# Column-group convolutions from staged input, a new table of the order of work, and two layernorms normalised by ScalarE, in a Mamba-and-MLP block

## The chip, the cores and the metric

The kernel runs on one core of one Trainium2 chip. The metric is the device time of one launch in microseconds (us). The core has five engines that run their own instruction queues and meet at semaphores: TensorE (PE in the profile, with its weight loads as PEld), VectorE (DVE), ScalarE (ACT), GpSimd (POOL) and SyncE (SP), which here only issues transfers (DMA) from one queue. TensorE reads SBUF and writes PSUM; all data is fp32.

## The reference, cut to what matters

The input `u` is 8 x 512 x 256. For each of the 8 batches:

```python
x = x + layernorm(attn(layernorm(x)))        # attn: a bidirectional selective scan (Mamba)
x = x + layernorm(ffn(layernorm(x)))         # ffn: silu(x Wg) * (x Wu) Wd, int weights / 127

# attn, for r in (forward, backward in time):
x_in, z = split(x @ in_proj.T)               # 512 channels each
xc = silu(causal_conv4(x_in) + b)            # one 4-tap filter for each channel
dt, B, C = split(xc @ x_proj.T)              # 64 + 16 + 16
dt = softplus(dt @ dt_w.T + dt_b)
h = exp(dt * A) * h + dt * xc * B            # 512 channels x 16 states, over 512 times
y = sum_n h[n] * C[n] + D * xc
out = ((y_fwd + y_bwd) * silu(z)) @ out_proj.T
```

The layernorms have no weights: `(x - mean) / sqrt(var + 1e-5)`.

## The kernel before, in words

A batch is worked in 32 steps: 16 states of the forward scan, then 16 of the backward. A step has four slots, one for each tile of 128 channels (`j`) and also one for each tile of 128 times (`t`). So a batch has 128 slots. In each step

- ScalarE makes four decay tiles `exp(dt * A)` (L547), into a ring of four PSUM banks, one for each slot;
- POOL makes two double tiles of `drive = dt * x * B` (L487), B coming by a broadcast DMA (L407);
- DVE runs two scans of two tiles each (L802), at slots 0 and 2;
- PE transposes the states of the step before, tile of time by tile of time (L654), into two PSUM banks `h_t`;
- DVE multiplies three of the four tiles by C and adds them up (L826); the fourth (t = 1) goes by ScalarE (`h_scaled`, L561) and POOL (L506).

Everything else of a batch is fitted in between as *pieces*: the tail of the batch before (TAIL: gating, output projection, both later layernorms, the MLP) and the head of the batch after (NEXT: layernorm, transposes `x_t`, `in_proj`, convolutions, `x_proj` (dt, B and C), `dt_fwd`, and the terms with D, `d_term`). All products of pieces go through two PSUM banks in turn (`banks`, one for each *fill*), and the bank of a fill is free when ScalarE or DVE has read the fill before the last.

`place` puts the pieces at slots once, when the program is built, from the tables `LATER_ORDER`, `WORK` (units of PE work), `PAIR_WORK` (units allowed for each two slots) and `LAGS` (how many slots after PE's piece each other engine has its part). The last and first batches use the same lists without NEXT or TAIL (`ENDING`, `STARTING`). All engines run their lists strictly in order, so a piece that waits holds up the steady work behind it: on PE the transposes, on ScalarE the decays, on DVE the scans.

The places that the change touches:

- ScalarE switches between three function tables: exp (decays, layernorm), softplus (`dt_*`), silu (`conv_*`, `z`, `gate_proj`). Each piece that needs another one is a detour of two table loads (L533, L601, L631, L635) and the work between.
- A convolution of 128 channels is four accumulating 128x128 by 128x512 products (`conv_diag`, diagonal matrices that DVE makes at the start, L763) over the shifted, padded input `wide` in SBUF. `conv_fwd` of batch i+1 is in steps 20 to 24 of batch i, `conv_bwd` in steps 25 to 30.
- The two layernorms of inputs, `norm_in` (ahead of `x_t`) and `norm_x1` (ahead of `x1_t`): DVE makes mean and variance (`moments`), ScalarE makes `rstd` by ln and exp (`rstd_of`), and DVE subtracts and multiplies (`normalise`, four 128x256 instructions, L860).

## Time and profile before

| what | value |
|---|---|
| median of three runs | 2051.81 us (2050.97 to 2052.47) |
| the profiled execution's own time | 2052.22 us |
| its span, first to last instruction | 2050.4 us |
| busy: DVE, POOL, PE, ACT | 90%, 78%, 77%, 67% |
| mean granted clock of TensorE | 0.883 of full |
| first scan of batches 1 to 8 at | 50.1, 277.8, 522.1, 767.9, 1013.7, 1259.5, 1505.2, 1751.0 us |
| last scan starts at | 1980.9 us |
| table loads on ScalarE | 267 |

The page gives the busy share of each engine; none of them waits for anything outside of the core except at the start. The third to seventh batches take 245.7 or 245.8 us each, so one of them can be looked at for all. From the start of a scan to the start of the second next one is one step.

### The profile page before, as it was taken

The numbers are of one execution on the slowest core, as the hardware profiler recorded it, in microseconds if no ns is written. First come the engines' busy times: TensorE is split into PE (matmuls) and PEld (weight loads), VectorE is DVE, ScalarE is ACT, GpSimd is POOL, SyncE is SP. The second block draws the span as 40 slices with busy tenths as digits, with TensorE's granted clock in tenths as the row PEclk, the third lists the DMA queues.
The fourth block names the chain that finished last, engine by engine and source line by source line (L and its number), as shares of the span: only waits on it lengthen the run. The fifth ranks groups of instructions, "written<-read, shape, count | busy, mean of one in ns | idle before, by whom it ended". The sixth has DMA issues, their size and how long they took to land. (4 is left out here: it accounts for less than half of the span.)

```text
span 2050.4 us, 23519 instructions
## 1 busy us (share of the span) xinstructions
PE 1577.8 (77%) x6976; PEld 1008.3 (49%) x6976; DVE 1836.2 (90%) x1879; ACT 1372.4 (67%) x1976; POOL 1590.6 (78%) x844
## 2 busy tenths in 40 slices
PE   7778677787867878778777887778877787868567
PEld 3454454454645445454553545445454454645454
DVE  4999899998989989899898998999898998988982
ACT  3777747758667685767857677685866768666531
POOL 1988887788868887688876888778887888878950
PEclk9989778999988999899988999899998999989558
DMA  3111111010201111111110111101111011101100
GB/s 118 57 33 41 31 57 37 32 52 28 67 27 41 42 47 47 29 39 47 47 42 29 49 37 57 37 26 50 29 57 38 31 52 32 52 31 37 47 21 11
DMA packets 55568, 86.42 MB, mean 42 GB/s; under 512 B 7954, under 2 KB 21522, under 8 KB 55444
## 3 DMA queue, kind: packets, MB, share of 16 engines
q1 hardware_dynamic: 55444, 84.92, 13.7%
q8 instruction: 59, 0.97, 0.2%
q14 instruction: 65, 0.53, 0.1%
HBM read 80.18 MB, written 4.72 MB: 41 GB/s over the span
## 5 line engine op out<-in xcount | busy, mean ns | idle before, releaser
L487 POOL TENSOR_TENSOR drive<-dtx,b_wide 128x1024 f32<-128x1024 f32 x512 | 1205.8, 2360 | 242.7 <-DVE h L802 241.6
L802 DVE TENSOR_TENSOR_SCAN h<-decay,drive 128x1024 f32<-128x1024 f32 x512 | 1166.6, 2279 | 59.1 <-issue 54.4
L654 PE MATMUL h_t<-ident,h 128*128 128x128 f32 x4096 | 636.4, 301 | 314.3 <-DVE acc L826 289.7
L547 ACT ACTIVATE decay<-dt,a_neg 128x511 f32<-128x511 f32 x1024 | 661.3, 681 | 290.2 <-DVE h L802 287.3
L654 PEld LDWEIGHTS h_t<-ident,h 128*128 128x128 f32 x4096 | 516.0, 155 | 606.5 <-DVE h L802 449.9
L826 DVE SCALAR_TENSOR_TENSOR acc<-h_t,c_nat,acc 128x512 f32<-128x512 f32 x765 | 538.1, 730 | 46.6 <-PE h_t L654 41.3
L506 POOL TENSOR_TENSOR acc<-acc,h_scaled 128x512 f32<-128x512 f32 x255 | 324.3, 1272 | 11.4 <-ACT h_scaled L561 11.3
L561 ACT ACTIVATE h_scaled<-h_t,c_nat 128x512 f32<-128x512 f32 x256 | 174.6, 682 | 226.4 <-PE h_t L654 208.7
L694 PE MATMUL banks<-wide,conv_diag 128*128 128x512 f32 x512 | 248.9, 606 | 25.5 <-ACT dt L624 18.8
L533 ACT ACT_TABLE_LOAD x183 | 234.8, 1283 | 3.2
L518 POOL TENSOR_TENSOR dtx<-dt,xc 128x512 f32<-128x512 f32 x64 | 80.8, 1268 | 142.5 <-ACT dt L624 142.5
L694 PE MATMUL banks<-normed_t,w_up 128*128 128x512 f32 x192 | 118.7, 741 | 42.1 <-ACT wide L635 28.9
L694 PE MATMUL banks<-normed_t,w_in 128*128 128x512 f32 x256 | 144.0, 672 | 4.0 <-ACT proj L606 2.8
L694 PEld LDWEIGHTS banks<-wide,conv_diag 128*128 128x128 f32 x512 | 88.1, 192 | 104.5 <-issue 63.7
L694 PE MATMUL banks<-normed_t,w_gate 128*128 128x512 f32 x192 | 105.6, 668 | 15.0 <-ACT normed_t L591 10.3
L694 PE MATMUL banks<-w_down,wide 128*128 128x256 f32 x384 | 103.1, 420 | 0.9 <-DVE wide L918 0.9
L694 PE MATMUL banks<-proj,w_dt 97*128 97x512 f32 x128 | 80.7, 730 | 14.3 <-ACT wide L635 10.1
L694 PEld LDWEIGHTS banks<-w_down,wide 128*128 128x128 f32 x384 | 79.5, 217 | 13.3 <-issue 1.9
L918 DVE SCALAR_TENSOR_TENSOR wide<-banks,wide 128x512 f32<-128x512 f32 x48 | 32.9, 686 | 57.1 <-PE banks L694 56.6
L694 PEld LDWEIGHTS banks<-normed_t,w_up 128*128 128x128 f32 x192 | 38.4, 222 | 81.8 <-ACT wide L635 33.9
L694 PE MATMUL banks<-skip_diag,xc 128*128 128x128 f32 x512 | 70.5, 296 | 9.7 <-ACT xc L601 8.8
L694 PE MATMUL banks<-w_out,wide 128*128 128x256 f32 x256 | 71.7, 434 | 4.4 <-DVE wide L888 4.3
(75 smaller groups left out, 922.7 us busy)
## 6 DMA issues: line engine op xcount, KB each, us to landing
b_wide<-b_rows SPq DMA_DIRECT2D x256, 256.0 KB, 3.2
x<-in_u SPq DMA_DIRECT2D x16, 512.0 KB, 5.1
out<-x SPq DMA_DIRECT2D x16, 256.0 KB, 2.2
w_in<-in_in_proj_w SPq DMA_DIRECT2D x1, 1024.0 KB, 6.2
acc<-in_w_gate SPq DMA_DIRECT2D x1, 768.0 KB, 5.5
acc<-in_w_up SPq DMA_DIRECT2D x1, 768.0 KB, 7.0
...
```

The costliest lines, as they stand in the source:

```text
L487: pool.tensor_tensor(drive[:, at:at + 2, :], dtx[:, r, j:j + 2, :], b_wide[:, step % B_RING, :].unsqueeze(1).broadcast_to([P, 2, L]), ALU. ...
L506: pool.tensor_tensor(summed, summed, h_scaled[:, (STEPS * row.index() + step) % SCALED, :], ALU.add).then_inc(pool_acc_made, 1)
L518: pool.tensor_tensor(dtx[:, r, arg, :], dt[:, r, arg, :], xc[:, r, arg, :], ALU.mult).then_inc(dtx_made, 1)
L533: act.preload_act_table_set(TABLES[which])
L547: act.activation(decay[:, slot % RING, lo:lo + L - 1], dt[:, r, j, lo:lo + L - 1], ACT.Exp, scale=a_neg[:, r, j, n:n + 1]).then_inc(decay_ ...
L561: act.activation(h_scaled[:, (STEPS * row.index() + step) % SCALED, :], h_t[:, ON_POOL % 2, :], ACT.Copy, scale=c_nat[:, row.parity, r, ON ...
L654: last = pe.transpose(h_t[:, number % 2, j * P:(j + 1) * P], h[:, step % 2, j, t * P:(t + 1) * P], ident[:, :])
L694: last = pe.matmul(into, *pairs[k], start=(k == 0), stop=(k == len(pairs) - 1))
L802: dve.tensor_tensor_scan(pair(h[:, step % 2], j), pair(decay, bank), pair(drive, slot % DRIVES), 0.0, ALU.mult, ALU.add).then_inc(scan_mad ...
L826: dve.scalar_tensor_tensor(out=summed, in0=h_t[:, number % 2, :], scalar=c, in1=summed, op0=ALU.mult, op1=ALU.add).then_inc(acc_made, 1)
L918: dve.scalar_tensor_tensor(out=hidden[:, arg, :], in0=BANK(f), scalar=SCALE * SCALE, in1=hidden[:, arg, :], op0=ALU.mult, op1=ALU.mult).th ...
```

## The change: what it does

Three things:

1. **Convolution.** The input of the convolution is no longer taken from a padded tile in SBUF. ScalarE writes each `in_proj` tile into `x` (two tiles at a time), SP stores it to DRAM (`x_rows`, with three zeros on either side), and loads it back with four DMAs so that 32 channels x 4 shifts fill the 128 partitions (`x_taps`). One product with a 128x32 matrix (`conv_taps`) then does all four taps of 32 channels, and the four products of a tile write to four column groups, that is partitions 0, 32, 64 and 96 of the bank. There are four products for each tile as before, but they are independent and 32 columns wide. DVE makes `conv_taps` with 8 small instructions in place of 32.
2. **The table.** The convolution counts as 1 unit and not 4; `PAIR_WORK` is 1.75 and not 2; a new kind of piece `x_load` has gaps of its own; both directions of the convolution of a tile come in one pair, read by ScalarE in one detour; `dt_*` pieces stand at least four slots apart; `dt_bwd` and `out_proj` come earlier, and ScalarE's parts stand 2 slots after PE's and not 4.
3. **The layernorms.** `normalise` moves from DVE to ScalarE: from `rstd` it makes `-rstd` (one instruction), `shift = -mean * rstd` (four of one column) and then `x * rstd + shift` (four of 128x256), each with scale and shift from a column in SBUF.

The core of the diff:

```diff
-PAIR_WORK = 2.0
+PAIR_WORK = 1.75
-DT_GAP = 0
-NORM_GAP = {"norm_x1": (2, 3), "norm_in": (4, 3)}
+DT_GAP = 4
+NORM_GAP = {"norm_x1": (2, 5), "norm_in": (4, 5)}
...
-        "conv_fwd": (4, 4), "conv_bwd": (4, 4), "x_proj": (4, 4), "c_t": (.5, 1), "d_term": (2, 2)}
+        "conv_fwd": (1, 1), "conv_bwd": (1, 1), "x_proj": (4, 4), "c_t": (.5, 1), "d_term": (2, 2)}
...
-    "act": {"": (4, {"conv_bwd": 2, "norm_x1": 2, "x_t": 2, "conv_fwd": 2, "z": 2})},
+    "act": {"": (2, {"norm_x1": 4, "norm_in": 4, "x_t": 2, "conv_fwd": 2, "z": 2, "in_proj": 2})},
...
-PAIRED |= {("conv_fwd", j, NEXT): ("conv_fwd", j + 1, NEXT) for j in range(0, J, 2)}
-PAIRED |= {("conv_bwd", j, HERE): ("conv_bwd", j + 1, HERE) for j in range(0, J, 2)}
+PAIRED |= {("conv_fwd", j, NEXT): ("conv_bwd", j, NEXT) for j in range(J)}
...
+            def load_taps(row, j):
+                sp.wait_ge(x_rows_stored[j], row.count(16, 16))
+                for k in range(D_CONV):
+                    sp.dma_start(x_taps[k * CH:(k + 1) * CH, j % 2, :, :],
+                                 x_rows[row.parity, j, :, k:k + L + PAD].rearrange("(g c) t -> c g t", c=CH)).then_inc(x_taps_loaded[j % 2], 16)
...
+                if name == "in_proj":
+                    emptied(sp, row, ("in_proj", arg))
+                    sp.dma_start(x_rows[row.parity, arg, :, PAD:PAD + L], x_in[:, arg % 2, :]).then_inc(x_rows_stored[arg], 16)
+                if name == "x_load":
...
+                    if arg >= 2:
+                        sp.wait_ge(bank_filled, Fill(row, "conv_bwd", arg - 2).filled())
+                    load_taps(row, arg)
...
+            def normalise(kind, count, src, into):
+                act.wait_ge(ln[kind]["rstd"], count)
+                act.activation(minus_rstds[:, :], rstds[kind][:, :], ACT.Copy, scale=-1.0).then_inc(ln[kind]["minus"], 1)
+                act.wait_ge(ln[kind]["minus"], count)
+                for t in range(T):
+                    last = act.activation(shifts[kind][:, t:t + 1], mean_vars[kind][:, t, 0:1], ACT.Copy, scale=minus_rstds[:, t:t + 1])
+                last.then_inc(ln[kind]["shift"], 1)
+                act.wait_ge(ln[kind]["shift"], count)
+                for t in range(T):
+                    last = act.activation(into(t), src(t), ACT.Identity, scale=rstds[kind][:, t:t + 1], bias=shifts[kind][:, t:t + 1])
+                last.then_inc(ln[kind]["normed"], 1)
...
-                    taps = wide[:, arg * (L + PAD):(arg + 1) * (L + PAD) + PAD]
-                    last = products([(conv_diag[:, 0, arg, tap, :], taps[:, tap:tap + L]) if name == "conv_fwd" else
-                                     (conv_diag[:, 1, arg, tap, :], taps[:, 2 * PAD - tap:2 * PAD - tap + L])
-                                     for tap in range(D_CONV)], span=share(D_CONV))
+                    r = int(name == "conv_bwd")
+                    pe.wait_ge(x_taps_loaded[arg % 2], row.count(16 * D_CONV * J // 2, 16 * D_CONV * (arg // 2 + 1)))
+                    for g in range(GROUPS):
+                        last = pe.matmul(banks[g * CH:(g + 1) * CH, f.bank, :], conv_taps[:, r, arg, g, :], x_taps[:, arg % 2, g, r * PAD:r * PAD + L],
+                                         start=True, stop=True)
```

How the table moves the work of a middle batch, at three places. On ScalarE in steps 5 to 7, where `norm_x1` falls, before (`log_var_x` and `rstd_x` are the layernorm's parts, `z` the gate of the scan):

```order
L547 ACTIVATE decay<-dt,a_neg 128x511 x2
L561 ACTIVATE h_scaled<-h_t,c_nat 128x512
L547 ACTIVATE decay<-dt,a_neg 128x511 x4
L561 ACTIVATE h_scaled<-h_t,c_nat 128x512
L576 ACTIVATE log_var_attn<-mean_var_attn,eps 128x2
L578 ACTIVATE rstd_attn<-log_var_attn 128x2
L576 ACTIVATE log_var_x<-mean_var_x,eps 128x4
L578 ACTIVATE rstd_x<-log_var_x 128x4
L547 ACTIVATE decay<-dt,a_neg 128x511 x2
L631 ACT_TABLE_LOAD
L631 ACTIVATE z<-banks 128x512 x2
L533 ACT_TABLE_LOAD
```

and changed:

```order
L590 ACTIVATE decay<-dt,a_neg 128x511 x2
L604 ACTIVATE h_scaled<-h_t,c_nat 128x512
L619 ACTIVATE log_var_x<-mean_var_x,eps 128x4
L621 ACTIVATE rstd_x<-log_var_x 128x4
L626 ACTIVATE minus_rstds<-rstd_x 128x4
L629 ACTIVATE shift_x<-mean_var_x,minus_rstds 128x1 x4
L633 ACTIVATE hidden<-x,shift_x,rstd_x 128x256 x4
L590 ACTIVATE decay<-dt,a_neg 128x511 x2
L691 ACT_TABLE_LOAD
L691 ACTIVATE z<-banks 128x512 x2
L576 ACT_TABLE_LOAD
L590 ACTIVATE decay<-dt,a_neg 128x511 x2
```

The layernorm's part is now ten instructions and stands half a step behind a `dt` detour and directly ahead of a `z` detour; `out_proj`'s parts (`attn`) stand one and two steps earlier, and a second `dt` detour follows `z`.

On ScalarE from step 26 on, where the head of the next batch ends, before (`dt`: `dt_fwd`, `xc`: `conv_bwd`):

```order
L533 ACT_TABLE_LOAD
L624 ACTIVATE dt<-banks 128x512
L601 ACT_TABLE_LOAD
L601 ACTIVATE xc<-banks,b_conv 128x512
L533 ACT_TABLE_LOAD
L547 ACTIVATE decay<-dt,a_neg 128x511 x4
L561 ACTIVATE h_scaled<-h_t,c_nat 128x512
L601 ACT_TABLE_LOAD
L601 ACTIVATE xc<-banks,b_conv 128x512
L533 ACT_TABLE_LOAD
L547 ACTIVATE decay<-dt,a_neg 128x511 x4
L561 ACTIVATE h_scaled<-h_t,c_nat 128x512
```

and changed (`proj`: `x_proj`, `acc`: `d_term`):

```order
L666 ACTIVATE proj<-banks 96x512
L590 ACTIVATE decay<-dt,a_neg 128x511 x2
L576 ACT_TABLE_LOAD
L684 ACTIVATE dt<-banks 128x512
L576 ACT_TABLE_LOAD
L590 ACTIVATE decay<-dt,a_neg 128x511 x2
L604 ACTIVATE h_scaled<-h_t,c_nat 128x512
L676 ACTIVATE acc<-banks 128x512
L590 ACTIVATE decay<-dt,a_neg 128x511 x2
L576 ACT_TABLE_LOAD
L684 ACTIVATE dt<-banks 128x512
L576 ACT_TABLE_LOAD
```

Before, six detours for `conv_bwd` and `dt_fwd` (13 table loads) stand in steps 26 to 30, behind two for `conv_fwd` in steps 22 and 24; two of them have only one pair of decays between them. Changed, four detours with two `xc` each stand in steps 22 to 25 (four decays and `h_scaled` between them) and four with one `dt` in steps 27 to 30.

On PE in steps 21 to 23, before (`conv_diag`: a convolution's product; `h_t`: the transposes of the scan):

```order
L694 MATMUL banks<-normed_t,w_in 128x512
L694 MATMUL banks<-wide,conv_diag 128x512
L654 MATMUL h_t<-ident,h 128x128 x8
L694 MATMUL banks<-wide,conv_diag 128x512 x2
L654 MATMUL h_t<-ident,h 128x128 x8
L694 MATMUL banks<-wide,conv_diag 128x512 x2
```

and changed (`x_taps,conv_taps`: the new product, 8 for the two directions of one tile):

```order
L754 MATMUL banks<-normed_t,w_in 128x512 x2
L714 MATMUL h_t<-ident,h 128x128 x8
L772 MATMUL banks<-x_taps,conv_taps 32x512 x8
L714 MATMUL h_t<-ident,h 128x128 x16
L772 MATMUL banks<-x_taps,conv_taps 32x512 x8
```

The products of four slots stand in one, ahead of the transposes of slots 2 and 3 of the step.

## Rows read from the trace of the kernel before

**Rows 1.** The page: busy time by engine, granted clock in 40 slices.

```profile
PE 1577.8 (77%) x6976; PEld 1008.3 (49%) x6976; DVE 1836.2 (90%) x1879; ACT 1372.4 (67%) x1976; POOL 1590.6 (78%) x844
PEclk9989778999988999899988999899998999989558
```

**Rows 2.** Waits of DVE: for whom, us in total, times, longest.

```profile
DVE wide L918 <- PE banks L694: 56.6, 16, 11.3
DVE h L802 <- issue: 54.4, 36, 2.6
DVE acc L826 <- PE h_t L654: 41.3, 28, 3.6
```

**Rows 3.** Nine late steps: length, busy PE PEld DVE ACT POOL, clock, DMA.

```profile
1920.98:1978.02 57.04, 34.92 (x146) 28.22 (x145) 57.04 (x46) 29.58 (x46) 50.51 (x26) 0.50 0.11 38
```

**Rows 4.** The same columns, the fifth batch in six stretches.

```profile
1013.73:1049.93 36.20, 29.52 (x161) 21.48 (x160) 35.96 (x37) 19.68 (x32) 29.26 (x16) 0.92 0.17 53
1049.93:1074.93 25.00, 17.94 (x85) 12.86 (x84) 24.88 (x36) 16.87 (x28) 17.84 (x10) 0.84 0.10 32
1074.93:1095.81 20.88, 16.60 (x57) 8.98 (x56) 14.06 (x13) 13.88 (x19) 14.39 (x8) 0.78 0.09 26
1095.81:1143.22 47.41, 36.04 (x155) 20.76 (x154) 46.62 (x50) 37.08 (x50) 37.05 (x21) 0.93 0.11 34
1143.22:1185.53 42.31, 36.46 (x162) 24.56 (x160) 41.45 (x45) 22.86 (x39) 36.13 (x20) 0.88 0.17 50
1185.53:1259.47 73.94, 56.22 (x264) 33.63 (x263) 64.23 (x52) 63.20 (x84) 64.14 (x35) 0.97 0.14 44
```

**Rows 5.** DVE in order of time, steps 8 and 9 of that batch.

```profile
1082.59 1.41 DVE L826 SCALAR_TENSOR_TENSOR acc<-h_t,c_nat,acc 128x512 f32<-128x512 f32 x2 [2.53 <-PE h_t L654]
...
1091.13 0.69 DVE L918 SCALAR_TENSOR_TENSOR wide<-banks,wide 128x512 f32<-128x512 f32 x1 [4.29 <-PE banks L694]
```

**Rows 6.** Groups by line: busy us, mean ns, idle before, releasers.

```profile
L547 ACT ACTIVATE decay<-dt,a_neg 128x511 f32<-128x511 f32 x1024 | 661.3, 681 | 290.2 <-DVE h L802 287.3
L533 ACT ACT_TABLE_LOAD x183 | 234.8, 1283 | 3.2
L694 PE MATMUL banks<-wide,conv_diag 128*128 128x512 f32 x512 | 248.9, 606 | 25.5 <-ACT dt L624 18.8 <-ACT xc L601 2.9 <-ACT wide L594 2.8
L601 ACT ACTIVATE xc<-banks,b_conv 128x512 f32<-128x512 f32 x64 | 42.2, 686 | 11.0 <-PE banks L694 10.5
L624 ACT ACTIVATE dt<-banks 128x512 f32<-128x512 f32 x64 | 37.5, 597 | 4.5 <-PE banks L694 4.0
L860 DVE TENSOR_SCALAR x<-x,mean_var_in,rstd_in 128x256 f32<-128x256 f32 x32 | 28.0, 934 | 0.6 <-ACT rstd_in L578 0.6
L860 DVE TENSOR_SCALAR wide<-x,mean_var_x,rstd_x 128x256 f32<-128x256 f32 x32 | 18.2, 629 | 0.6 <-ACT rstd_x L578 0.6
L578 ACT ACTIVATE rstd_x<-log_var_x 128x4 f32<-128x4 f32 x8 | 1.6, 205 | 0.3
```

**Rows 7.** In order of time, steps 22 (ACT, DVE) and 29.

```profile
1187.19 1.28 ACT L601 ACT_TABLE_LOAD   x1
...
1192.45 2.29 DVE L802 TENSOR_TENSOR_SCAN h<-decay,drive 128x1024 f32<-128x1024 f32 x1 [0.44 <-issue]
...
1241.35 2.29 DVE L802 TENSOR_TENSOR_SCAN h<-decay,drive 128x1024 f32<-128x1024 f32 x1 [2.63 <-issue]
```

**Rows 8.** In order of time, the start: convolutions, first projection evacuated.

```profile
27.96 7.03 PE L694 MATMUL banks<-wide,conv_diag 128*128 128x512 f32 x16
...
39.50 0.59 ACT L606 ACTIVATE proj<-banks 96x512 f32<-96x512 f32 x1 [3.78 <-PE banks L694]
```

**Rows 9.** DVE in order of time: first scan; normalisation at the end.

```profile
50.09 2.29 DVE L802 TENSOR_TENSOR_SCAN h<-decay,drive 128x1024 f32<-128x1024 f32 x1 [1.53 <-POOL drive L487]
...
2005.68 1.38 DVE L860 TENSOR_SCALAR wide<-x,mean_var_x,rstd_x 128x256 f32<-128x256 f32 x4 [0.60 <-ACT rstd_x L578]
```

**Rows 10.** DMA issue: count, KB each, us from issue to landing.

```profile
out<-x SPq DMA_DIRECT2D x16, 256.0 KB, 2.2
```

117 lines of the change are left out of this document (74 added, 43 removed).

## The prediction

> **What bounds the kernel now.** I read the page first. DVE is busy 90% of the span, POOL 78%, PE 77%, ACT 67%; TensorE's granted clock hovers between its two levels and falls late [rows 1]. So DVE is near its bound, and 214 us of its span are idle. Its waits come next: 57 us for PE at the MLP's product (L918), 54 us ahead of a scan with no releaser named, 41 us for PE's transposes [rows 2]. The reader is to see that none of them is long; they come again in each batch.
>
> Then I cut the fifth batch into stretches of steps. The measure is the nine late steps of the last batch, which have no fills: 57.04 us, all of it DVE busy, at half clock (1.2 GHz), with PE busy for 34.9 and ACT for 29.6 us [rows 3]. So a bare step is 6.34 us and belongs to DVE; it asks 3.3 us of ACT; half clock costs it nothing. A batch of 32 bare steps is 202.8 us; the fifth takes 245.7 (the sum of the six stretches [rows 4]). The other 42.9 us are 24.4 us of DVE work for pieces (227.2 busy less 202.8) and 18.5 us of idle time. The idle time is in two places: 6.8 us in steps 8 and 9, 9.7 us in steps 22 to 31 (third and last stretch [rows 4]).
>
> Why DVE waits there: in steps 22 to 31 ACT is busy for 63.2 of 73.9 us. A detour of ACT for two `conv_fwd` is two table loads of 1.28 and two reads of about 0.65, 3.9 us [rows 6]. It starts behind `h_scaled`, at 1187.19 and so 1.6 us into the step [rows 7], and the next two decays need 1.3 us more, so the next step's scan can start at 6.8 and not at 6.34. Indeed it starts at 1192.45 behind 0.44 us of idle time. In step 29 a detour stands one pair of decays behind another, and the scan waits 2.63 us [rows 7]. So the rule that I use is: **a lone detour of up to 3.8 us is free, one of 3.9 us costs 0.5, and detours one pair apart cost nearly their full sum above the slack.** In steps 8 and 9, DVE waits 2.53 us for transposes queued behind the gate product at a clock of 0.78 on average, and 4.29 us for `up_proj` [rows 5], whose bank ACT frees only with a detour that stands two slots later in its list than DVE's read.
>
> **The change, part by part.** By stretch of a middle batch, before to changed:
>
> *DVE's normalising goes.* Four instructions of 0.934 us and four of 0.629 [rows 6]: 3.7 and 2.5 us. DVE is idle for 0.1 us in steps 5 to 7 and for 0.8 in 10 to 15 [rows 4], so DVE gains both unless ACT is late. The 0.934 is more than twice what the same kind of instruction takes with POOL idle (1.38 us for four at the end [rows 9]).
>
> *ACT's normalising comes.* Nine instructions for each layernorm: five tiny ones, bounded below by the 0.205 us of a 128x4 [rows 6], above by 0.3; four of 128x256 with scale and bias columns, between 0.205 and the 0.686 of a 128x512 with a bias column [rows 6]. That is 1.8 to 4.2 us; I take 0.23 and 0.45, together 3.0, and with the 0.5 for ln and exp and some gaps 3.7 us for the piece.
>
> - Steps 0 to 4: DVE busy 36.0, and `out_proj` 1 with the statistics of `norm_x1` move in from steps 5 to 7. There they are what is left of 24.9 less 19.0 (three bare steps) less 2.5, so 3.4. Changed 39.4, before 36.2: **+3.2**.
> - Steps 5 to 7: DVE has nothing extra, but ACT has 9.8 us of its steady work, `dt` 3.16, the layernorm 3.7, `z` 3.8, `dt` 3.16, `z` 3.8, together 27.4. It comes in about 1.9 us ahead (the decays of a pair, 1.3 us, can be made while the pair before is scanned, 3.2 us): 25.5. Before 25.0: **+0.5**. Here the removed DVE work buys nothing: ACT takes its place.
> - Steps 8 and 9: `up_proj` moves behind the read that frees its bank, and `up_proj` 1 into step 10, so the 4.29 us wait goes. 13.4 of DVE work and 1.0 of idle: 14.4, before 20.9: **-6.5**. What is late next is the gate product at half clock, for which I leave the 1.0.
> - Steps 10 to 15: busy 46.6, less 3.7, plus 0.65 for `up_proj` 1, plus 1.9 in step 12, where ACT's gate detour (3.8) and layernorm (3.7) stand one pair apart: 45.5, before 47.4: **-1.9**.
> - Steps 16 to 21: busy 41.45; 41.5, before 42.3: **-0.8**.
> - Steps 22 to 31: busy 64.2; four detours of 3.9 us in a row at 0.5 each, those with one `dt` (3.16 to 3.8) free: 66.2, before 73.9: **-7.7**.
>
> The sum is 232.5 us, or -13.2. POOL has 198.8 us of work in a batch, summed over the stretches [rows 4], and stays hidden. This accounting is blind to waits for the two banks and for half clock. Made for the kernel before it would miss the waits of steps 8 and 9 and half of those in 26 to 30, so I give back 2.2 us: **-11 for a middle batch**, six of them -66.
>
> *The convolution on PE.* No row shows column groups. Now a tile is eight records (two to a product) at 0.44 us each, 16 in 7.03 us [rows 8], so 3.5 us. Changed it has as many of the same 512 columns. If the four groups run beside each other a tile takes 0.9; if the second record of one group runs with the first of the next, 2.2; if they run one by one, 3.5. Bounds are 0.9 and 3.5 us; I take 1.5, nearer the low end. Two tiles come between PE's transposes 1 and 2, where it has from 0.6 to about 4.0 us of a step before DVE's next sum is late: 3.0 us fit.
>
> Outside the sum: the Trainium skill ("TensorE: Matmul & The Clock Gate", Measured speedup vs the span model) gives 2.38 times for three column groups of 32 by 512, in estimate 1.2 to 1.5 us a tile here. The same skill ("TensorEngine Tiling (Array Packing)", Key Properties) speaks against the change in one thing: a change of tiling mode drains TensorE. Eight such changes a batch fall on the four places above; no row here shows the price of one.
>
> *The way through DRAM.* `x_taps` needs one store and four loads for each tile. The nearest landing is 2.2 us for 256 KB [rows 10], so about 5 us with the issues, and the table leaves 11 slots, some 17 us. Hidden in a middle batch; if that cover fails PE waits with the transposes behind it. SP's loads of B queue behind these, for up to 4 us of PE's pace, and are issued two steps ahead: nothing.
>
> *The start.* The first scan is at 50.09 and the first projection is read at 39.50 [rows 8, 9]. Added: the layernorm on ACT, +2; store and load twice in series (two buffers), about 5 each, where eight tiles of convolution stand instead of four; taken off: 2 us for each of four tiles, and DVE's 24 fewer small instructions, which were under PE's work. Together **+5** (from 0, to +18 if a tile is 3.5 us).
>
> *The first batch* has the head of the next in it (-7.7, and -3.7 +1.9 for `norm_in`), and `conv_bwd` has left its steps 0 to 5 (-2.5): **-12**. *The last batch* keeps steps 0 to 9 (-2.8) and a thinner 10 to 15: **-5**. *The end*: DVE's 1.38 us [rows 9] becomes ACT's 3.5 or so and nothing covers it: **+2.5**.
>
> **Sum**: 5 - 12 - 66 - 5 + 2.5 = -75.5. The profiled execution took 2052.2 us, 1.8 more than its span, 0.4 more than the median of the runs. 2052.2 - 75.5 = 1976.7; I say **1976 us**.
>
> **The rivals.**
>
> *The column groups run one by one* (slower). A tile is 3.5 us, two are 7.0 in a gap of 3.4. PE reaches its transposes 2 and 3 at 7.6, DVE's sums end at 9.4, so steps 22 to 25 take 9.4 and not 6.85: +10 for each of seven batches, +70, and +13 more at the start. 1976 + 83 = 2059, 0.3% slower than before. It decides from 2.2 us a tile upwards. For it: every product in the trace goes by its columns, and no row shows two at once. Against: the four are independent and write to partitions of their own.
>
> *ACT and the half clock bound more than I see.* If the layernorm's piece is 5.0 us and not 3.7 (tiny instructions that wait for each other by semaphore), that is 2.6 a batch. The change takes PE work out of steps 20 to 30, and the clock falls where PE is idle more: steps 8 and 9 show 0.78 and 2.53 us of waiting for it [rows 4, 5]. One more such place is 2.5 us. Together +5 for each of seven batches: 1976 + 35 = 2011.
>
> *The table does more than I see.* If the waits that I gave back (2.2 a batch) do not come and the start costs nothing: 1976 - 15 - 5 = 1956.
>
> *The staged input is late.* Landing twice as slow as its neighbours would still be within 17 us; at worst the start, +5.
>
> **How the numbers follow.** The forecast with its own spread of 10 us either side 0.58, the lower rival 0.12, the ACT and clock rival 0.18, one by one 0.12. The range has 8 in 10 between 1945 and 2020; it leaves out column groups one by one. A measurement of this kernel tells 0.2% (4 us) from no change. Faster is all but the last rival and a little of the third: 0.86; within 0.2% 0.03; slower 0.11.
>
> **What would show each step.** The middle batches at 235 us from first scan to first scan; no L860 on DVE and ACT's part about 3.5 us; DVE's long idle times in steps 6 and 7 just behind `z` and `dt` detours; 0.5 us of idle time behind each `conv` detour and none of 2.5; the wait for PE at the MLP's product near zero; eight records of a convolution in 1 to 2 us; PE never waiting for `x_taps` but at the start; the first scan at 55. Wrong would be: convolution tiles of 3.5 us; middle batches over 240; or a new releaser (a DMA) among PE's longest waits.

## The result

| | changed | before | predicted |
|---|---|---|---|
| median of the runs, us | 1985.09 (4 runs, 1981.89 to 1986.45) | 2051.39 (4 runs, 2050.44 to 2052.47) | 1976 (1945 to 2020) |
| ratio to before, 95% interval | 0.9674 (0.9658 to 0.9691) | | 0.963 |
| the profiled execution: own time, span, us | 1986.45, 1984.7 | 2052.2, 2050.4 | |
| mean granted clock | 0.878 | 0.883 | |

The change makes the kernel 3.3% faster, and the time is within the range. The sum was -75.5 us and the profiled executions differ by 65.8, so it misses by 9.7. The single terms miss by more, in both directions: the start and the first batch came out 25.9 us worse than forecast, the middle and last batches 16.1 us better. That the total lies this near is in part luck:

| term | predicted, us | measured, us | in the trace |
|---|---|---|---|
| start, to the first scan | +5 | **+26.4** | 50.1 to 76.5 |
| first batch | -12 | -7.5 | 227.7 to 220.2 |
| six middle batches | -66 | **-76.4** | 245.5 to 232.8 on average |
| last batch, to its last scan | -5 | -10.7 | 229.9 to 219.2 |
| end | +2.5 | +2.5 | 69.6 to 72.0 |

(The measured terms are the distances between the starts of DVE's scans in order of time; unrounded they add up to -65.8. Each is read from one profiled execution.)

The page of the changed kernel, busy time by engine, and DMA bytes (before: [rows 1]):

```profile
PE 1426.5 (72%) x6976; PEld 912.0 (46%) x6976; DVE 1788.8 (90%) x1792; ACT 1397.8 (70%) x2109; POOL 1589.2 (80%) x840
...
DMA packets 81585, 128.65 MB, mean 65 GB/s; under 512 B 13490, under 2 KB 27058, under 8 KB 81460
```

PE has lost 151 us of work though it issues as many instructions, DVE 47, and ACT has gained 25. DVE is still at 90%, of a shorter span.

Waits of DVE in the changed kernel (for whom, us in total, times, longest; before: [rows 2]):

```profile
DVE h L869 <- issue: 77.1, 67, 4.9
DVE decay L859 <- ACT decay L590: 42.9, 2, 42.3
DVE hidden L975 <- PE banks L754: 28.1, 11, 14.0
...
DVE acc L893 <- PE h_t L714: 2.9, 6, 1.3
```

The two waits for PE, 56.6 and 41.3 us before, are now 28.1 and 2.9; half of the 28.1 is one wait of the last batch. The wait ahead of a scan has grown from 54.4 to 77.1. The view names no releaser for it; in the fifth batch each of these waits in steps 22 to 30 ends within 0.1 us of the end of ACT's second decay. The second row is new in size: 42.3 us ahead of the first scan.

The fifth batch in the six stretches of [rows 4] (length, busy PE PEld DVE ACT POOL, clock, DMA share, GB/s):

```profile
995.44:1035.65 40.21, 31.38 (x173) 24.91 (x173) 39.55 (x53) 24.38 (x37) 34.12 (x18) 0.88 0.15 49
1035.65:1058.29 22.64, 16.16 (x68) 9.33 (x67) 19.26 (x17) 22.34 (x38) 17.48 (x10) 0.88 0.11 31
1058.29:1072.53 14.24, 12.11 (x56) 7.69 (x55) 13.46 (x11) 11.03 (x18) 12.87 (x7) 0.88 0.12 38
1072.53:1115.51 42.98, 30.66 (x139) 16.68 (x137) 42.84 (x46) 34.87 (x55) 35.88 (x20) 1.00 0.12 38
1115.51:1157.31 41.80, 32.73 (x156) 22.09 (x157) 41.62 (x45) 20.85 (x36) 35.39 (x19) 0.92 0.46 113
1157.31:1227.74 70.43, 50.32 (x288) 29.46 (x287) 64.08 (x52) 63.43 (x86) 62.95 (x35) 0.89 0.32 85
```

| steps | before | predicted | measured |
|---|---|---|---|
| 0 to 4 | 36.2 | 39.4 | 40.2 |
| 5 to 7 | 25.0 | 25.5 | **22.6** |
| 8, 9 | 20.9 | 14.4 | 14.2 |
| 10 to 15 | 47.4 | 45.5 | **43.0** |
| 16 to 21 | 42.3 | 41.5 | 41.8 |
| 22 to 31 | 73.9 | 66.2 | **70.4** |
| batch | 245.7 | 232.5 (235 with what was given back) | 232.3 |

The sum of the stretches was met to 0.2 us, by three misses that cancel.

The convolution, one of the two open prices (PE in order of time, steps 22 and 23: start, us, instructions; the new product is L772):

```profile
1158.54 1.92 PE L772 MATMUL banks<-x_taps,conv_taps 128*32 128x512 f32 x16
...
1164.70 3.29 PE L772 MATMUL banks<-x_taps,conv_taps 128*32 128x512 f32 x16
```

Sixteen records are two tiles. They take 1.92 us at full clock, 0.9 for a tile and some overlap of the ends, where before one took 3.5 [rows 8]: the four groups run fully side by side. In the records four products start within 0.02 us of each other. The second row is the same work in a stretch with a granted clock of 0.57, 1.65 us a tile.

The layernorm on ACT, the other open price (start of the kernel):

```profile
6.44 0.30 ACT L619 ACTIVATE log_var_in<-mean_var_in,eps 128x4 f32<-128x4 f32 x1 [3.58 <-DVE mean_var_in L920]
...
7.24 0.85 ACT L629 ACTIVATE shift_in<-mean_var_in,minus_rstds 128x1 f32<-128x1 f32 x4
8.13 2.07 ACT L633 ACTIVATE x<-x,shift_in,rstd_in 128x256 f32<-128x256 f32 x4
```

From 6.44 to 10.20 it is 3.76 us, against 3.7 taken.

The start, SP's issues and PE (start, us, count):

```profile
13.81 6.59 SPq L493 DMA_DIRECT2D x_rows<-x  x4
20.44 1.48 SPq L467 DMA_DIRECT2D x_rows<-x  x2
25.85 3.87 SPq L453 DMA_DIRECT2D x_taps<-x_rows  x8
29.77 0.93 SPq L467 DMA_DIRECT2D x_rows<-x  x2
38.60 4.19 SPq L453 DMA_DIRECT2D x_taps<-x_rows  x8
...
32.80 3.64 PE L772 MATMUL banks<-x_taps,conv_taps 128*32 128x512 f32 x16 [10.57 <-DMA x_taps<-x_rows]
...
45.89 3.64 PE L772 MATMUL banks<-x_taps,conv_taps 128*32 128x512 f32 x16 [4.88 <-DMA x_taps<-x_rows]
50.79 1.94 PE L772 MATMUL banks<-x_taps,conv_taps 128*32 128x512 f32 x8 [1.26 <-DMA x_taps<-x_rows]
53.52 5.97 PE L754 MATMUL banks<-xc,w_xproj 128*96 128x512 f32 x8 [0.80 <-ACT xc L661]
```

The convolutions are cheap, and each waits for its `x_taps`. Four things are in a row on SP: four stores of the edges, 6.6 us to issue; the stores of tiles 0 and 1, that ACT had ready at 17.5 and 19.4; their loads; and the stores of tiles 2 and 3 behind those loads. The first projection (last row) begins 17.7 us later than before, where it began at 35.82 and took 3.65 us; from there to the first scan it is 23.0 us instead of 14.3. A load of a tile is four DMAs:

```profile
x_taps<-x_rows SPq DMA_DIRECT2D x128, 257.5 KB, 5.6
```

So a tile is 1.03 MB, and each of its four transfers lands 5.6 us after its issue (median of all batches). The prediction had 2.2 us, from one transfer of 256 KB [rows 10].

### The profile page after: what moved, and what is told of

Same layout as the page of the kernel before. It is cut to its first block and busy times, and to the rows that moved or that the text cites. A ratio compares the mean times of both kernels' runs of the same rounds, so it can differ in the third digit from the quotient of the medians.

```text
span 1984.7 us, 23836 instructions
## 1 busy us (share of the span) xinstructions
PE 1426.5 (72%) x6976; PEld 912.0 (46%) x6976; DVE 1788.8 (90%) x1792; ACT 1397.8 (70%) x2109; POOL 1589.2 (80%) x840
## 5 line engine op out<-in xcount | busy, mean ns | idle before, releaser
L869 DVE TENSOR_TENSOR_SCAN h<-decay,drive 128x1024 f32<-128x1024 f32 x512 | 1168.3, 2282 | 85.4 <-issue 77.1
L714 PE MATMUL h_t<-ident,h 128*128 128x128 f32 x4096 | 672.3, 307 | 505.0 <-DVE acc L893 460.1
L754 PE MATMUL banks<-w_down,hidden 128*128 128x256 f32 x384 | 94.1, 385 | 0.9 <-DVE hidden L975 0.9
L772 PE MATMUL banks<-x_taps,conv_taps 128*32 128x512 f32 x512 | 81.4, 764 | 17.6 <-DMA x_taps<-x_rows 17.6
L754 PE MATMUL banks<-normed_t,w_up 128*128 128x512 f32 x192 | 92.9, 603 | 0.4
L754 PE MATMUL banks<-skip_diag,xc 128*128 128x128 f32 x512 | 77.1, 304 | 1.2 <-ACT c_nat L671 1.2
L754 PEld LDWEIGHTS banks<-skip_diag,xc 128*128 128x128 f32 x512 | 73.1, 220 | 6.5 <-issue 6.5
L754 PEld LDWEIGHTS banks<-normed_t,w_in 128*128 128x128 f32 x256 | 53.4, 230 | 44.7 <-issue 39.7
L754 PEld LDWEIGHTS banks<-w_down,hidden 128*128 128x128 f32 x384 | 69.6, 193 | 9.0 <-issue 1.7
L754 PE MATMUL banks<-proj,w_dt 97*128 97x512 f32 x128 | 69.1, 624 | 3.7 <-ACT z L691 2.0
L754 PE MATMUL banks<-w_out,hidden 128*128 128x256 f32 x256 | 64.5, 400 | 0.9 <-DVE hidden L947 0.9
L754 PE MATMUL banks<-xc,w_xproj 128*96 128x512 f32 x128 | 63.2, 612 | 0.8 <-ACT xc L661 0.8
```

The source lines that it names most:

```text
L714: last = pe.transpose(h_t[:, number % 2, j * P:(j + 1) * P], h[:, step % 2, j, t * P:(t + 1) * P], ident[:, :])
L754: last = pe.matmul(into, *pairs[k], start=(k == 0), stop=(k == len(pairs) - 1))
L772: last = pe.matmul(banks[g * CH:(g + 1) * CH, f.bank, :], conv_taps[:, r, arg, g, :], x_taps[:, arg % 2, g, r * PAD:r * PAD + L], start=Tr ...
L869: dve.tensor_tensor_scan(pair(h[:, step % 2], j), pair(decay, bank), pair(drive, slot % DRIVES), 0.0, ALU.mult, ALU.add).then_inc(scan_mad ...
```

## The experiments

### Which part brings what

**The changed kernel with the layernorms back on DVE.** The table keeps its gaps of five slots; ACT's part, which is then only `rstd`, stands 2 slots behind PE's and not 4.

```diff
-    "act": {"": (2, {"norm_x1": 4, "norm_in": 4, "x_t": 2, ...
+    "act": {"": (2, {"norm_x1": 2, "norm_in": 2, "x_t": 2, ...
...
-            def normalise(kind, count, src, into):      # ScalarE
+            def normalise(kind, count, src, into):      # VectorE, as before
```

> The changed kernel with both input layernorms normalised by VectorE again (four 128x256 instructions each); everything else, the table included, stays. My theory: both steps count. In steps 5 to 7 ScalarE's detours leave 3.4 us of idle time a batch and VectorE's 2.5 us would fill it: about -1 a batch. In steps 10 to 15 VectorE is busy and its 3.7 us come on top. So +2.8 a batch, +20 over seven, less 2 at the start and 2.5 at the end: about 2000 us. Rival, the moved work only changes its engine and ScalarE is as late as VectorE was: 1981 (start and end alone).

Measured: 2021.76 us (0.9854, 0.9839 to 0.9868), 36.7 us above the changed kernel. Middle batches take about 237.7 us, and step 5 takes 11.4 us instead of 6.3. Groups of DVE in this kernel:

```profile
L926 DVE TENSOR_SCALAR hidden<-x,mean_var_x,rstd_x 128x256 f32<-128x256 f32 x32 | 37.7, 1238 | 0.6 <-ACT rstd_x L621 0.6
L926 DVE TENSOR_SCALAR x<-x,mean_var_in,rstd_in 128x256 f32<-128x256 f32 x32 | 22.2, 755 | 0.6 <-ACT rstd_in L621 0.6
```

Four of these instructions take 1.38 us with POOL idle [rows 9]. One took 0.63 (`norm_x1`) and 0.93 us (`norm_in`) before [rows 6], and takes 1.24 and 0.76 here: the price is that of the place, and the new table puts the layernorm beside three of POOL's products. In step 5 the four take 5.19 us. So DVE's work does come back, but not as the theory had it: in the fifth batch steps 10 to 15 take 3.0 us more (3.7 expected), and steps 5 to 7 take 3.1 us more, where the theory had 1 us less. The Trainium skill ("GPSIMD Engine Reference", Specifications) lists POOL's SBUF interfaces as shared with VectorE, with contention for DVE instructions in a two-port mode or with two SBUF inputs. The trace agrees in so far as these instructions take 0.35 us with POOL idle and 1.24 beside POOL's products; it doesn't show in which mode they run. ACT's instruction of the same size takes 0.59 us in both tables.

**The kernel before with the layernorms on ACT, and nothing else.**

```diff
-NORM_GAP = {"norm_x1": (2, 3), "norm_in": (4, 3)}
+NORM_GAP = {"norm_x1": (2, 5), "norm_in": (4, 5)}
...
-                    normalise("x1", ...)                # VectorE
+                    normalise(kind, count, ...)         # ScalarE, behind rstd
```

> The kernel before with the layernorm part of the change alone (and its gaps of 5 slots). My theory: VectorE loses 6.2 us a batch, but ScalarE's longer pieces of 3.5 us stand one pair of decays from a z and a gate detour in the old table and give most of it back: -1.5 a batch, +4.5 at start and end together, about 2045. Rival, the work on VectorE is what binds and ScalarE has room: -6.2 a batch, about 2013.

Measured: 2070.02 us (1.0088, 1.0073 to 1.0103): slower than before, outside both expectations. DVE's largest wait in it, and then ACT and DVE in order of time in step 12:

```profile
DVE wide L925 <- PE banks L711: 90.2, 29, 14.0
...
1114.19 0.29 ACT L578 ACTIVATE log_var_in<-mean_var_in,eps 128x4 f32<-128x4 f32 x1
...
1119.15 1.28 ACT L652 ACT_TABLE_LOAD   x1
1120.44 1.08 ACT L652 ACTIVATE wide<-banks 128x512 f32<-128x512 f32 x2
...
1124.91 0.69 DVE L925 SCALAR_TENSOR_TENSOR wide<-banks,wide 128x512 f32<-128x512 f32 x1 [4.90 <-PE banks L711]
```

Before, the same wait, for `up_proj`, was 56.6 us in 16 times [rows 2]. In the old table the layernorm stands on ACT ahead of the gate detour (L652) that reads the gate product, and PE's product for `up_proj` waits 3.4 us for that detour and then takes 3.8 us, so DVE's read of it comes 4.9 us late. This wait comes in each of the six middle batches, 4.6 to 4.9 us. The same edit makes the kernel 37 us faster in one table and 18.6 slower in the other.

**The changed kernel with full-width products.** All four groups' matrices in each product, so all 128 columns: the values of the four groups are mixed. Everything else stands.

```diff
-    pe.matmul(banks[g * CH:(g + 1) * CH, f.bank, :], conv_taps[:, r, arg, g, :], ..., start=True, stop=True)
+    pe.matmul(BANK(f), conv_taps[:, r, arg, :, :].rearrange("p g c -> p (g c)"), ..., start=(g == 0), stop=(g == GROUPS - 1))
```

> The changed kernel with each of a tile's four convolution products as wide as the array (128 columns, all into the same bank, accumulated), so that they run one by one; the tile's four filters are mixed and the values are not the convolution's. Rival of the prediction: a tile takes 3.5 us and not 0.9, +10 a batch and +13 at the start, about 2068. Other: TensorE has room in steps 22 to 25 (busy for about 70%), and only the start pays, about 1998.

Measured: 2064.58 us (1.0064), 79.5 above the changed kernel. This is the rival "one by one" of the prediction made real. It had 2059 and steps 22 to 25 at 9.4 us each; they take 11.6, 9.5, 9.5 and 9.5. Steps 22 to 25, first of the changed kernel, then of this one:

```profile
1157.31:1187.25 29.94, 22.26 (x141) 10.98 (x140) 25.72 (x21) 28.50 (x38) 23.58 (x13) 0.89 0.52 126
```

```profile
1204.51:1244.73 40.22, 38.63 (x142) 20.46 (x141) 26.14 (x21) 28.93 (x38) 25.40 (x13) 1.00 0.39 94
```

With full-width products PE is busy for 38.6 of 40.2 us, at full clock throughout. With column groups the stretch is ACT's (28.5 of 29.9); PE is busy for 22.3 us and is granted 0.89.

**The table and the staged input alone**, both parts undone.

```diff
-                    normalise(kind, count, ...)         # ScalarE
+                    normalise("x1", ...)                # VectorE
...
-    pe.matmul(banks[g * CH:(g + 1) * CH, f.bank, :], conv_taps[:, r, arg, g, :], ...
+    pe.matmul(BANK(f), conv_taps[:, r, arg, :, :].rearrange("p g c -> p (g c)"), ...
```

> The changed kernel with both parts undone: DVE normalises again (as in e1_norm_on_dve) and the convolution's products are full-width, one by one, on values that are mixed (as in e3_full_width). The table, the staged input and its transfers stay. e1_norm_on_dve cost 36.7 us and e3_full_width 79.5. Theory (the two parts act at different places, steps 5 to 12 and steps 22 to 25, so they add up): 2101 us, and so the new table and the staging by themselves would make the kernel 50 us slower. Rival (they overlap: a PE that is late hides the wait for DVE's normalising, or the clock rises where PE is busier): 2065 to 2085 us.

Measured: 2109.21 us (1.0280, 1.0266 to 1.0294). The sum of the two costs, 36.7 and 79.5, puts it at 2101; the rival's 2085 is out. So table and staging by themselves make the kernel 58 us slower than before, and cheap products and ACT's layernorm turn this into 66 faster. Undone together the two parts cost 124 us, 8 more than one by one; where the 8 come from wasn't followed.

### The rules of the prediction

**The kernel before, DVE's read of `up_proj` two slots later.**

```diff
+                late = 2 if engine == "dve" and name == "up_proj" else 0
-                mine.append((min((slot + by_name.get(name, lag)) // 2 * 2 + 1, ...
+                mine.append((min((slot + late + by_name.get(name, lag)) // 2 * 2 + 1, ...
```

> The kernel before, with one edit: DVE reads up_proj two slots later in its list, behind ACT's read that frees the bank. Theory (the wait of 4.29 us in step 9 is this order and nothing else, and the changed table gained it by moving up_proj): step 9 falls from 11.9 to about 7.6 us, 4.3 us less in each of seven batches, about 2021 us. Rival (what up_proj feeds, the MLP's gate and out projection, is late itself and the wait only moves to the next step or to the layernorm behind it): about 2050 us, step 9 short and one of steps 10 to 15 longer by as much.

Measured: 2066.47 us (1.0075, 1.0060 to 1.0090). The theory falls. Step 9 does fall, from 11.9 to 8.8 us, but step 8 rises from 9.0 to 10.4, steps 10 to 15 by 2.5 us in all, and step 28 from 8.4 to 11.5; a middle batch takes 249.2 us and not 245.8. The rival had the first half of it (the wait moves), not the second. PE in step 28, before and here, the same four products:

```profile
1232.01 1.99 PE L694 MATMUL banks<-wide,conv_diag 128*128 128x512 f32 x4 [2.69 <-ACT dt L624]
```

```profile
1239.77 3.62 PE L695 MATMUL banks<-wide,conv_diag 128*128 128x512 f32 x4 [2.69 <-ACT dt L625]
```

The wait for ACT is the same 2.69 us, the order is the same, the products take 3.62 us instead of 1.99: they are at half clock here, and DVE's sums wait 4.3 us behind them. The clock of step 28 is 0.73 here and 0.99 before. What decides which stretch gets the half clock when work moves elsewhere in the batch was not isolated.

**The changed kernel, the two directions of a convolution read in two detours.**

```diff
-PAIRED |= {("conv_fwd", j, NEXT): ("conv_bwd", j, NEXT) for j in range(J)}
...
-    ... "conv_fwd": 2, "z": 2, "in_proj": 2})},
+    ... "conv_fwd": 2, "conv_bwd": 4, "z": 2, "in_proj": 2})},
```

> The changed kernel, with conv_fwd and conv_bwd of a tile read by ACT in two detours, two slots apart, instead of in one: four more pairs of table loads in a batch. Theory (the rule of the prediction: detours one pair of decays apart cost nearly their sum above the slack; here each pays two table loads of 1.28 us): steps 22 to 31 grow by about 9 us, the whole to about 2048 us. Rival (a lone detour of 3.2 us hides, and the pairing bought little): under 15 us in all, 2000 us at most.

Measured: 2045.23 us (0.9968), 60 above the changed kernel; the theory had 63. Steps 22 to 31 take 80.2 us, 9.8 more. Steps 22 to 25:

```profile
1188.54:1224.70 36.16, 25.16 (x138) 10.56 (x137) 26.00 (x21) 35.08 (x42) 25.21 (x13) 0.81 0.42 104
```

ACT is busy for 35.1 of 36.2 us. It has 14 whole table loads in these four steps where it had 8, 7.7 us more, and the steps follow ACT's sum; a whole batch has 42 loads and not 34. Without this one line of pairing 60 of the 66 us of gain are gone.

**The changed kernel, the loads of `x_taps` done twice** from the second batch on (the second copy goes to DRAM, where nobody reads it).

```diff
+                if not row.first():
+                    for k in range(D_CONV):
+                        sp.dma_start(spare[row.number, j, k, :, :, :], x_rows[row.parity, j, :, k:k + L + PAD]...)
```

> The changed kernel with each x_taps load followed by a second one of the same bytes into unused DRAM (from the second batch on). My theory: the transfers are hidden in a middle batch with 17 us of room: within 3 us of the changed kernel, 1985 to 1988. Rival, the loads of B behind them come late and GpSimd with them (it waits 44 us for B in the changed kernel, none before): +4 a batch, about 2010.

Measured: 2009.78 us (0.9805, 0.9784 to 0.9826), the rival's. A middle batch takes 235.4 us, the first one 7.6 us more than in the changed kernel. The transfers of `x_taps` land in 7.6 us (median) instead of 5.6. Steps 22 to 25 (DMA share, the column before the last, is 0.94), and the waits for transfers in the whole run:

```profile
1171.65:1202.11 30.46, 22.76 (x139) 11.59 (x138) 25.81 (x21) 27.49 (x37) 20.70 (x12) 0.83 0.94 220
...
POOL drive L536 <- DMA b_wide<-b_rows: 41.5, 7, 8.4
PE banks L778 <- DMA x_taps<-x_rows: 32.1, 11, 11.3
```

In the changed kernel POOL waits 43.8 us for B, 21 times over all batches and at most 3.4 us, and PE 17.6 us for `x_taps`, all at the start. With the second copy POOL's wait is one of 5.8 to 6.9 us in each of five middle batches, and PE's are at most 1.5 us there: what comes late is B. In the first batch both wait. So the cover in a middle batch is real, and less than a factor of two wide.

### The start

**The edges' stores issued ahead of the weights.**

```diff
+            sp.wait_ge(consts_made, 1)
+            for parity in range(2):
+                for first in (0, PAD + L):
+                    sp.dma_start(x_rows[parity, :, :, first:first + PAD]...
             for r, d in enumerate(("fwd", "bwd")):
                 sp.dma_start(w_xproj[:, r, :, :], ...
...
-            sp.wait_ge(consts_made, 1)
-            for parity in range(2):
...
```

> The changed kernel, with SP's four small stores of the edge columns of x_rows issued ahead of the loads of weights that follow in_proj's, and so about 10 us earlier. They take SP 6.6 us to issue (13.8 to 20.4 us in the changed kernel's trace), and the store of the first two tiles waits behind them from 17.5 to 20.4. Theory (the start is a chain: pads, store, loads, convolution, store, loads, convolution): everything behind comes 2.9 us earlier, the first scan at 73.6 instead of 76.5, in all about 1982 us. Rival (the loads of the weights that x_proj needs come later and hold it up, or the convolutions are bound by the bytes of their loads): first scan at 76 or later, 1985 us.

Measured: 1984.94 us, the first scan at 75.2; the runs tell no difference from the changed kernel. The profile shows 1.3 us of the 2.9, and not by the theory. The four stores are now issued in 2.2 us, so the 6.6 us were their place behind the weights and not their small elements:

```profile
8.59 2.16 SPq L443 DMA_DIRECT2D x_rows<-x  x4
```

The store of tile 0 goes out 2.5 us earlier and lands at 26.3 us, where it landed at 25.8 before the edit, and the last products of a convolution that wait for `x_taps` begin at 50.95, where they began at 50.79. The 1.3 us come behind that, on TensorE: those last products take 1.07 us and not 1.94, and the first projection 5.29 and not 5.97, at a granted clock of 0.69 and not 0.61. So a first scan compares two versions only where these products take equally long. They do in the four versions that follow (1.06 to 1.07 and 5.34 to 5.37 us); in e1_norm_on_dve they take 1.07 and 3.67.

**And four buffers for the first batch's tiles.**

```diff
+        def x_source(row, arg):
+            return hidden[:, arg, :] if row.first() else x_in[:, arg % 2, :]
...
-                    if arg >= 2:
+                    if arg >= 2 and not row.first():
```

> The kernel of e4a_pads_first, and in the first batch alone ACT reads the four projected tiles into four buffers of their own (hidden, unused then), so that tiles 2 and 3 don't wait for the stores of tiles 0 and 1 and their own stores stand ahead of the loads of x_taps 0 and 1. Theory (the start is long because store and load stand in series twice): the first scan at about 62 us and about 1971 us in all, 14 less than the changed kernel. Rival (the loads of x_taps are bound by their bytes, 1 MB a tile in about 5 us, one behind the other): only one landing of a store goes, the first scan at about 70 and 1979 us.

Measured: 1983.87 us, the first scan at 73.0: 2.2 us before e4a_pads_first and 3.5 before the changed kernel, where 14 were expected and the rival had 6. All four stores are issued by 22.9 us, the first at 17.4, and the load that needs only the first goes out at 25.8. The stores' time from issue to landing:

```profile
x_rows<-hidden SPq DMA_DIRECT2D x4, 256.0 KB, 7.1
```

**And the MLP's weights behind the loads of `x_taps`.**

```diff
-            sp.dma_start(gate_i32..., a["w_gate"]...)      # also w_up, w_down
...
                     load_taps(row, arg)
+                    if row.first() and arg == J - 1:
+                        sp.dma_start(gate_i32..., a["w_gate"]...)      # also w_up, w_down
```

> The kernel of e4b_no_buffer_wait, with the three loads of the MLP's integer weights (2.3 MB) issued behind the first batch's four loads of x_taps instead of ahead of its stores. In e4b_no_buffer_wait the four stores of x_rows took 7.1 us to land, and x_taps 0 went out at 25.76 us though tile 0 was stored at 17.4; DVE needs 9 us for these weights and idles from 33.6 to 69.4. Theory (the stores stand behind the weights' bytes in the DMA engines): the stores land in about 3 us, x_taps 0 goes out at 21, the first scan at about 68 instead of 73.0 us, in all about 1979 us, and a gain over the changed kernel that can be told. Rival (the stores are slow by themselves, or the weights now hold up the loads of B ahead of the first scan): first scan at 72 to 75 and 1984 us.

Measured: 1980.35 us (0.9641, 0.9628 to 0.9655), the first scan at 71.1. The stores now land in 2.4 us:

```profile
x_rows<-hidden SPq DMA_DIRECT2D x4, 256.0 KB, 2.4
```

So they did stand behind the weights' bytes, as the theory said. The gain is 1.9 us and not 5, since SP issues the fourth store (23.40, when ACT has read tile 3) ahead of the first load (23.84). Two stretches of this start (DMA share and GB/s are the last two columns):

```profile
24.00:46.00 22.00, 9.08 (x48) 1.90 (x48) 0.00 (x0) 4.63 (x7) 0.00 (x0) 0.69 0.98 208
...
46.00:52.00 6.00, 4.29 (x12) 1.33 (x13) 0.00 (x0) 0.85 (x2) 0.00 (x0) 0.74 1.03 369
```

From 24 to 46 us the DMA engines do little but load `x_taps`, and are full at 208 GB/s. From 46 to 52, with the weights in them, they are full at 369. At 208 GB/s a tile of 1.03 MB is 5.0 us of all sixteen engines, and four are 20.

**And half the bytes.** In the first batch two of the four groups of channels are left out, so its values lack half of their channels.

```diff
+                half = GROUPS // 2 if row.first() else GROUPS
-                    sp.dma_start(x_taps[k * CH:(k + 1) * CH, j % 2, :, :], ...
+                    sp.dma_start(x_taps[k * CH:(k + 1) * CH, j % 2, 0:half, :], ...
```

> The kernel of e9_weights_later, with the first batch's loads of x_taps cut to two of the four groups of channels (0.5 MB a tile instead of 1.03; the other half is set to zeros by POOL at the start, so the first batch's convolution misses half of its channels). It measures the bytes by themselves. Theory (the start's rise came mostly from the bytes: a tile takes 5 to 7 us from issue to landing because it is 1 MB, where the prediction took 2.2 us from a 256 KB transfer): two loads stand in series, so the first scan comes 5 us or more earlier than in e9_weights_later, if the theory there holds at about 62. Rival (the time is the fixed part of eight transfers and their order, not their bytes): within 1.5 us of e9_weights_later.

Measured: 1972.35 us (0.9612), the first scan at 63.9, 7.2 earlier. The loads, 128.8 KB each, land in 3.0 us:

```profile
x_taps<-x_rows SPq DMA_DIRECT2D x16, 128.8 KB, 3.0
```

**`x_proj` of the second direction behind the first scan** (all bytes again).

```diff
-    + [("dt_fwd", 0, HERE, 0), ("c_t", 0, HERE, 0)] + several("dt_fwd", HERE, range(1, J)) + [("x_proj", 1, HERE, 0)])
+    + [("dt_fwd", 0, HERE, 0), ("c_t", 0, HERE, 0)] + several("dt_fwd", HERE, range(1, J)))
...
-    [("c_t", 1, HERE, 2)]
+    [("x_proj", 1, HERE, 2), ("c_t", 1, HERE, 2)]
```

> The kernel of e9_weights_later, with the second direction's x_proj moved from ahead of the first scan into the first batch's steps, where the kernel before had it. In e9_weights_later it stands on PE from 60.64 to 64.24 us, ACT reads it until 64.87, and both ACT's first decay (66.18) and SP's first load of B (65.27, the store of B for x_proj 0 went out at 54.81) stand behind it; POOL waits from 64.92 to 68.66 for B. Theory (part of the start's rise is that the changed order puts this product and its read ahead of the first scan): SP loads B at 55 and the first scan follows POOL's four dtx, which end at 64.9, and one drive of 2.4 us: at about 67.5 instead of 71.1; the first batch takes the product in at up to 1 us; about 1977 us. Rival (the first batch pays it back, by 3.6 us of PE and a read): 1980 us or more, with the first batch at 224 us instead of 220.5.

Measured: **1974.69 us** (5 runs, 1970.47 to 1977.33; 0.9623, 0.9610 to 0.9636), the fastest complete version, 10.4 us below the changed kernel. The first scan is at 68.1 and the first batch takes 218.0 us, 2.5 less than in e9_weights_later: it pays nothing back. POOL's first two `drive`, in e9_weights_later, then here:

```profile
68.66 4.63 POOL L533 TENSOR_TENSOR drive<-dtx,b_wide 128x1024 f32<-128x1024 f32 x2 [3.75 <-issue]
```

```profile
65.65 4.63 POOL L533 TENSOR_TENSOR drive<-dtx,b_wide 128x1024 f32<-128x1024 f32 x2
```

The wait of 3.75 us for B, whose loads stood behind a store that stood behind `x_proj` 1, is gone.

## Why the prediction came out as it did

**DVE's bound and the bare step: right.** DVE is still busy for 90% of the span, and steps 18 and 19 take 6.34 us. The batch was put at 232.5 us and takes 232.3, but that closeness is luck: three of the six stretches miss, by 2.9, 2.5 and 4.2 us.

**The column groups: right in mechanism, high in size.** 1.5 us a tile was taken between bounds of 0.9 and 3.5; it is 0.9 at full clock and 1.65 in step 23. The room in the step was put at 3.0 us for two tiles. The rival "one by one" was priced at 2059 and measured at 2064.6 when it was built.

**The layernorm on ACT: right** (3.76 against 3.7 us). What was low is what DVE would have paid in the new table: the 3.7 us (`norm_in`) and 2.5 us (`norm_x1`) were prices of the old places [rows 6], and in the new ones e1_norm_on_dve shows 3.0 and 5.0, together 8.0 and not 6.2. The rival that had the layernorm's piece at 5.0 us is out.

**The term of steps 5 to 7: 2.9 us too high.** It summed 27.4 us of ACT's work for three steps. ACT is busy for 22.3 there. The first `dt` detour is over before step 5 begins (its table load is at 1031.28, step 5 at 1035.65), under the statistics that the prediction itself had put into step 4. The list of work was right, its borders weren't.

**The term of steps 10 to 15: 2.5 us too high.** DVE's own work was put 0.7 us too high (43.6 us where 42.84 are busy). The other 1.9 was the rule that detours one pair of decays apart cost nearly their sum, applied to the gate and the layernorm in step 12. DVE has 0.1 us of idle time in all six steps: it has a read of `up_proj` in each of steps 12 to 14 (0.6 us), and ACT made two decays ahead of the layernorm. The rule was taken from steps in which DVE has nothing but scans and sums; here DVE's other work covers the detour.

**The term of steps 22 to 31: 4.2 us too low.** DVE is idle there for 6.3 us and not 2.0: 4.2 in steps 22 to 25 and 2.0 in steps 29 and 30. ACT in order of time in steps 22 and 23:

```profile
1157.83 0.60 ACT L654 ACTIVATE x<-banks 128x512 f32<-128x512 f32 x1 [3.54 <-PE banks L754]
...
1159.55 0.67 ACT L604 ACTIVATE h_scaled<-h_t,c_nat 128x512 f32<-128x512 f32 x1
1160.24 1.28 ACT L661 ACT_TABLE_LOAD   x1
1161.53 1.26 ACT L661 ACTIVATE xc<-banks,b_conv 128x512 f32<-128x512 f32 x2
1162.82 1.28 ACT L576 ACT_TABLE_LOAD   x1
1164.11 2.52 ACT L590 ACTIVATE decay<-dt,a_neg 128x511 f32<-128x511 f32 x4
1166.57 0.67 ACT L604 ACTIVATE h_scaled<-h_t,c_nat 128x512 f32<-128x512 f32 x1
```

Four things add to it:

- The rule of 0.5 us for a lone detour of 3.9 was applied to four in a row. The round of detour, four decays and `h_scaled` is 7.02 us without a gap, and step 23 takes 7.0, where 6.85 was forecast. The prediction's own 3.3 and 3.9 us give 7.2: a slack can be used once, and in a row of full steps the busier engine's sum is the length. Over four steps this is 0.7 us. e8_conv_reads_apart, with six more table loads and 6.2 us more in these four steps, shows the same bound from the other side.
- Step 22 takes 8.2 us. ACT waits 3.54 us for a product of `in_proj` (first row), so its `h_scaled`, and the detour behind it, starts 1.2 us later in the step than in step 23.
- In step 24 ACT waits 0.70 us for a convolution in a stretch with a granted clock of 0.78: the half clock, which the prediction had as a rival of 2.5 us in one place.
- In steps 29 and 30 DVE waits 1.03 and 1.00 us behind detours with one `dt`, which the prediction had as free. Each has one more read of a product beside it, which the prediction had (its 3.8 us), and ACT waits 0.84 and 0.52 us for that product, which it hadn't. POOL, which it took as hidden, is busy for 7.46 and 7.43 us of these two steps of 7.46 and 7.43, so it is at its bound there too; its `drive` is ready 0.3 and 0.7 us ahead of ACT's decays.

**What was given back, 2.2 us a batch: not due.** It was meant for waits that the accounting doesn't see. Such waits came (steps 22, 24, 29 and 30), and two terms that were too high made up for them. The six middle batches came out 10.4 us better than forecast; without this term, 13.2 us in six batches, the forecast would have been 2.8 too good.

**Steps 8 and 9: right in size (14.4 against 14.2), not shown in cause.** The prediction ascribed 4.29 us to the order of one read. Made alone on the kernel before, this edit wins 1.7 us in the two steps and loses 5.1 in the rest of the batch. In the changed kernel other pieces around these steps stand elsewhere too; which of them makes the place quiet was not tried, so this gain of 6.6 us a batch has no cause shown.

**The start: the step that failed.** "Store and load twice in series, about 5 each" was hidden behind tiles that cost 2 us less, for +5 (at most +18); it is +26.4, and the first scan, expected at 55, is at 76.5. The runs take part of it apart:

| what | us | from |
|---|---|---|
| bytes of `x_taps`, the half of them | 7.2 | e10_half_taps against e9_weights_later |
| stores behind loads of `x_taps` and of weights | 4.1 | e4b_no_buffer_wait and e9_weights_later (2.2 and 1.9) |
| `x_proj` 1 ahead of the first scan | 3.0 | e12_projection_later |
| last convolution and first projection at a lower clock | 1.3 | e4a_pads_first (1.94 and 5.97 us, there 1.07 and 5.29) |
| not taken apart | 10.8 | the rest of 26.4 |

If the other half of the bytes costs as much as the first, the rest is 3.6 us; that wasn't run. Before, the first projection took 3.65 us at full clock, so up to 1.6 of the rest is clock again. The layernorm on ACT has no row: in e1_norm_on_dve the first scan is at 74.0, but its last `x_taps` product begins 0.4 us later than in the changed kernel, and the 2.5 us are TensorE's clock behind it (its first projection takes 3.67 us). Of the prediction's +2 for it PE's transposes show 1.2 us (they begin at 9.15 there and at 10.34 in the changed kernel), and nothing is left when `x_taps` lands.

Three errors stand behind the term. The landing was sized from one 256 KB transfer, where a tile is 1.03 MB. SP's queue was read for the loads and not for what stands ahead of them: stores of tiles behind the weights' bytes, and behind loads of `x_taps`. And the product `x_proj` 1, which the diff shows in the new start's list, was not priced at all. That the convolutions would cost less was right and bought nothing, since each waits for its `x_taps`.

**"Hidden in a middle batch": right as it stands, wrong in its reserve.** "Landing twice as slow as its neighbours would still be within 17 us; at worst the start, +5": in e7_taps_twice the transfers land in 7.6 us instead of 5.6, and it cost 24.7 us, all behind the start. The 17 us were counted for the transfer alone; the loads of B share the engines. "Nothing" for the loads of B holds in the changed kernel: POOL waits 43.8 us for them, but DVE waits for POOL's `drive` only once, 3.5 us ahead of the first scan.

**The first and last batch** (-7.5 and -10.7 against -12 and -5) miss by about as much as each other with opposite signs. In the first, 2.2 us come back when B's loads and `x_proj` 1 are put in order (218.0 in e12_projection_later); the rest wasn't followed, nor was the last batch.

**The end: right in the sum, by luck.** 2.5 us were forecast and 2.5 measured. The layernorm accounts for 1.8 of it (from `rstd` to the next table load 6.16 us instead of 4.36, where e1_norm_on_dve has 4.36). The stretch from the last scan to the first `log_var_attn` is 1.8 us longer (19.2 instead of 17.4), and what follows the layernorm is 1.1 us shorter; neither was in the prediction.
